# Dense products of constant tiles on TensorE before and in the opening of two attentions

**Profiler page.** How to read it: one execution, slowest core, us unless ns; L and a number is a source line. 1 busy time by engine, 2 the same in 40 slices (tenths; PEclk the granted TensorE clock), 3 DMA queues, 4 the chain that set the end, 5 groups by cost and what they waited for, 6 DMA issues and landing times. The chain is left out here.

```text
span 1477.3 us, 32112 instructions
## 1 busy us (share of the span) xinstructions
PE 1376.4 (93%) x10628; PEld 1028.3 (70%) x10628; DVE 980.2 (66%) x1909; ACT 727.1 (49%) x1243; POOL 252.2 (17%) x497
## 2 busy tenths in 40 slices
PE   5968999999899999999978799999899999999998
PEld 4855656666577665665657688888778878778886
DVE  5756788888523788888859666766656555475555
ACT  2322677777522377777743155545423432344444
POOL 4100112222110112322224211101312121000000
PEclk9985999999999599999998799999999998899999
DMA  8995567877476467777732100000000000000000
GB/s 279 380 375 172 143 176 192 202 193 187 116 230 213 99 160 185 194 189 191 198 98 86 33 1 1 0 0 1 1 1 1 0 1 0 1 15 29 14 29 29
DMA packets 103723, 163.14 MB, mean 110 GB/s; under 512 B 11424, under 2 KB 54048, under 8 KB 102368
## 3 DMA queue, kind: packets, MB, share of 16 engines
q1 hardware_dynamic: 102752, 161.29, 38.8%
q0 software_dynamic: 896, 0.92, 0.3%
HBM read 94.01 MB, written 67.63 MB: 109 GB/s over the span
## 5 line engine op out<-in xcount | busy, mean ns | idle before, releaser
L870 DVE TENSOR_REDUCE block_max<-bank 128x4 f32<-128x512 f32 x640 | 408.1, 683 | 98.5 <-PE bank L927 97.5
L844 ACT ACTIVATE attn_probs<-bank 128x512 f32<-128x512 f32 x640 | 348.2, 597 | 193.5 <-PE bank L927 191.0
L1294 PE MATMUL bank<-xt_sb,expert_parts_sb 128*128 128x512 f32 (+1 forms) x1536 | 367.7, 399 | 3.9 <-POOL tail_ones L1425 2.3
L1294 PEld LDWEIGHTS bank<-xt_sb,expert_parts_sb 128*128 128x128 f32 x1536 | 288.3, 189 | 72.5 <-POOL tail_ones L1425 2.4
L934 PE MATMUL bank<-k,q 48*128 48x512 f32 (+3 forms) x1024 | 314.9, 404 | 25.1 <-PEq L277 14.5
L947 PE MATMUL bank<-q,k 49*128 49x512 f32 (+3 forms) x1024 | 302.2, 373 | 3.6 <-DMA q<-q_parts 1.7
L1304 ACT ACTIVATE spare<-bank,ffn_bias 128x512 f32<-128x512 f32 x256 | 176.2, 690 | 221.0 <-PE bank L1294 205.5
L1313 DVE SCALAR_TENSOR_TENSOR spare<-spare,ffn_share 128x512 f32<-128x512 f32 x224 | 166.9, 756 | 116.7 <-ACT spare L1304 116.2
L947 PEld LDWEIGHTS bank<-q,k 49*128 49x128 f32 x1024 | 166.0, 194 | 102.4 <-ACT attn_probs L844 88.7
L927 PE MATMUL bank<-later,pick 64*128 64x128 bf16 (+2 forms) x1280 | 204.6, 244 | 0.0
L934 PEld LDWEIGHTS bank<-k,q 48*128 48x128 f32 x1024 | 171.9, 199 | 44.7 <-DVE block_max L870 23.5
(11 more groups left out here) (135 smaller groups left out, 1456.2 us busy)
## 6 DMA issues: line engine op xcount, KB each, us to landing
k<-k_parts SPq DMA_DIRECT2D x128, 192.0 KB, 3.6
q<-q_parts SPq DMA_DIRECT2D x128, 192.0 KB, 3.8
attn_v<-v_ones SPq DMA_DIRECT2D x64, 256.0 KB, 4.0
weighed<-attn_raw SPq DMA_DIRECT2D x64, 256.0 KB, 2.0
q_parts<-qkv_out_parts SPq DMA_DIRECT2D x16, 512.0 KB, 5.4
k_parts<-qkv_out_parts SPq DMA_DIRECT2D x16, 512.0 KB, 4.8
v_ones<-qkv_v SPq DMA_DIRECT2D x8, 1024.0 KB, 6.2
spare<-weighed SPq DMA_DIRECT2D x32, 256.0 KB, 4.1
```

The source lines that it names most:

```text
L844: act.activation(probs[r % 2][:, u, :], exp_bank[exp_bank_of(r, u)][:, :], ACT.Exp, scale=SCALE).then_inc(s_exp_read, 1)
L870: dve.tensor_reduce(out, blocks, AX.X, ALU.max).then_inc(s_max_read, 1)
L1294: mm = pe.matmul(self.unit_bank[u % 4][:, :], self.sh.expert_parts[wi][:, k, e, m * P:(m + 1) * P], self.sh.xt[:, xi, k, bass.ds(S * b, S) ...
```

**Old kernel.**

| what | before |
|---|---|
| median of 3 runs | 1473.81 us |
| the profiled execution, its own time | 1478.88 us |
| span of its trace | 1477.3 us |
| PE busy | 1376.4 us (93%) |
| DVE busy | 980.2 us (66%) |
| ACT busy | 727.1 us (49%) |
| mean granted clock of TensorE | 0.94 |
| L870, maximum of a unit on DVE | 640 times, mean 683 ns |
| L844, exponential of a unit on ACT | 640 times, mean 597 ns |

**Reference program.**

```python
def _causal_attn(q, k, v):
    scale = 1.0 / math.sqrt(q.shape[-1])
    scores = jnp.einsum('bthd,bshd->bhts', q, k) * scale
    t = q.shape[1]
    mask = jnp.tril(jnp.ones((t, t), dtype=bool))
    scores = jnp.where(mask, scores, -jnp.inf)
    attn = jax.nn.softmax(scores, axis=-1)
    return jnp.einsum('bhts,bshd->bthd', attn, v)
...
qkv = x @ Wqkv_w.T + Wqkv_b
...
ctx = _causal_attn(q, k, v)
ctx_c = ctx.reshape(b, s, d).transpose(0, 2, 1)
conv_out = jax.lax.conv_general_dilated(ctx_c, conv_w, window_strides=(1,), padding=[(1, 1)],
                                        dimension_numbers=('NCH', 'OIH', 'NCH')) + conv_b[None, :, None]
q2 = conv_out.transpose(0, 2, 1).reshape(b, s, NUM_HEADS, HEAD_DIM)
ctx2 = _causal_attn(q2, k, v)
out = ctx2.reshape(b, s, d) @ out_w.T + out_b
```

**Change tried.** A helper multiplies two constant tiles (128 rows, 128 columns of weights, 512 moving columns, bf16) into a bank that nothing reads at that time. It is called 40 times behind the last product of the projection, 10 times behind that of the convolution, and once behind each of the 20 units of maxima with which either attention begins.

```diff
+def keep_warm(pe, sh, bank, count):
+
+    for _ in range(count):
+        pe.matmul(bank[:, :], sh.pick[:, 0, :], sh.later[:, :].unsqueeze(1).broadcast_to([P, 512 // P, P]), start=True, stop=True)
...
@@ project_qkv, tensor
                 each_batch(pe, step)
+                pe.wait_ge(s_const, CONSTS + 4 * TILES)
+                keep_warm(pe, sh, ln.banks[0], 40)
...
@@ attention, tensor
                 pe.wait_ge(s_loaded[0], 16 * heads.COUNT)
                 for u in range(UNITS):
                     units(None, (0, 0, u))
+                    keep_warm(pe, sh, pv_bank, 1)
                 pe.wait_ge(s_loaded[1], 16 * heads.COUNT)
                 for u in range(UNITS):
                     units(None, (1, 1, u))
+                    keep_warm(pe, sh, pv_bank, 1)
...
@@ convolve, tensor
                 each_batch(pe, step)
+                keep_warm(pe, sh, sh.psum[0], 10)
```

**Predicted.** It took PE at half clock to bound some 19 us in each attention; full clock saves 7 to 9 each, about 16 together: 1473.8 - 16 = 1458 us, range 1451 to 1469.

**Outcome.** The kernel now needs 2.0% more time.

The kernel became slower. The changed kernel takes 1506.55 us (median of 4 runs, 1504.22 to 1508.79) and the kernel before, run beside it, 1472.94 us; the ratio is 1.0197, 95% interval 1.0168 to 1.0226.

The account below looks back on a forecast made before the run.

Parts of the forecast that it names:

- The clock is low from 115 to 150 and from 478 to 512, and the attentions' first groups are bound by it: Attention openings: clock about half; 131 to 150 and 493 to 512 us PE-bound, some 19 us each.
- 7 to 9 each: First groups of both attentions: at full clock each 19 us stretch shrinks by 7 to 9 us, about 16 together.
- The 40 products behind the projection and the 10 behind the convolution fit in pauses: Before the attentions: forty take 8.5 us, ending near 109 in the pause to 114.8; ten take 2.1 in 3 us.
- the clock will probably fall again in the rest of the first pause: Before attention 1: in the 6 us left after the forty products the clock probably falls again.
- One product per unit makes the prologue (the 20 units of maxima that open an attention) no longer: Attention openings: PE needs 0.6 to 0.7 us a unit at full clock, no more than DVE's 0.68 us reduction.
- Its products should restore the clock before group 0: Attention openings: dense products among the units bring full clock before group 0; if it falls again there, only 4 to 6 us remain.
- On the slower side, 12 us and 1486 us, with 1.1 us a unit: Both openings, clock not lifted: units 1.1 us instead of 0.8, adding 12 us, 1486 us; chance of slower 0.05.

**Why the prediction was wrong.**

**The main cause.** A product of 128 rows behind each of the 40 units of maxima made each unit take 1.6 us instead of 0.8, which is 16.1 and 15.4 us in the two attentions, together 31.5 of the 33.6 us by which the kernel became slower. The clock that it was to lift stayed at 0.50 (in attention 2 it fell to it 2 us after the first unit). Units work in alternate halves of TensorE's rows and overlap; a product over all rows stops that. The number that shows it: with the same 512 columns over only the 64 rows of one half the kernel took 1474.59 us beside 1476.17 for the kernel before, and with 128 rows written to the same two banks as those half products 1501.97 beside 1474.84.

The Trainium skill's page "TensorEngine Tiling (Array Packing)", section "Key Properties", says that a change of tiling mode, unlike a change of tile, drains TensorE. By that rule the trace agrees: a product of 128 rows among 64-row units left about 0.4 us a unit unexplained by columns, and one of 64 rows cost nothing. No run here separates this from a second reading, that the next unit's weights cannot be loaded while a product occupies all rows.

Point by point:

- *The clock is low from 115 to 150 and from 478 to 512, and the attentions' first groups are bound by it.* Right. In the one run with four products behind each unit the clock was 1.00 in the first groups, and the first 20 exponentials of the two attentions were begun within 14 us, where the kernel before took 21 and 22. That is 7 and 8 us, as forecast (7 to 9 each); of it 5.0 and 7.8 us were left in the time of the program behind either opening.
- *The 40 products behind the projection and the 10 behind the convolution fit in pauses, and the clock will probably fall again in the rest of the first pause.* Right on the time: with these 50 alone the kernel took 1476.64 us beside 1476.17. The fall came later than was thought. With the 50 alone it came at 113.9, 1.1 us before the first unit, and in the changed kernel at 114.6, 0.3 us behind it.
- *One product per unit makes the prologue (the 20 units of maxima that open an attention) no longer, since PE then needs 0.6 to 0.7 us a unit at full clock.* This step failed first. It added columns as if the rest of the unit stayed overlapped. In the changed kernel's short stretch at full clock in attention 2 two successive products start at 491.94 and 492.79, so a unit with its product takes 0.85 us, above DVE's 0.69. With four products behind each unit, at full clock throughout, a unit of attention 2 takes 32.1 / 20 = 1.6 us, and less three products of 0.21 us still 1.0.
- *Its products should restore the clock before group 0.* This step failed too. PE was full from 116 on and the clock stayed at 0.50 to about 165.8. It was not that constant tiles can't lift it: 20 of them in one burst ahead of the first unit lifted it in 3.2 us, and four per unit lifted it in attention 1 and held it through the prologue of attention 2. One per unit, with all the 48- and 64-row work between, did not; why one is too few is not shown.
- *On the slower side, 12 us and 1486 us, with 1.1 us a unit.* The condition, that the products don't lift the clock, came true, and the term for it was too small: a product was taken to add 0.3 us to a unit, from its columns alone, and it added 0.8. With the product cut to 128 columns a unit of attention 1 took 26.5 / 20 = 1.3 us, so about half of the 0.8 is columns (0.4) and about half is the lost overlap (0.4), which was not in the sum.

The Trainium skill's page "TensorE: Matmul & The Clock Gate", section "Part 1: The HAM clock gate (the "warmup" mystery)", says that the clock follows how busy TensorE has been recently and that activity releases the throttle. If busy is read as a full PE row of the profile, the trace disagrees: PE was full from 492 to 541 in windows of 2 us and the clock was 0.50 from 493.5 on. What the clock followed in its place, these runs do not show.

**What to carry to other kernels.**

Before placing filler work on TensorE, look whether the neighbours run in separate parts of the array: a filler over the whole array serialises them and costs more than its columns, while one in a free part may cost next to nothing (0.3 us for 20 products of 64 rows here). A busy PE row is no evidence that the clock will rise; look for a stretch of the same mixture in the trace. And set the gain against the price with the clock already up: in the one run with four products behind each unit, full clock in the first groups was worth 13 us, and the two openings grew by 38.

**What was not expected of the hardware.**

- The clock fell at about 493.5 while PE had been full for 2 us and had paused for less than 1 us before; with only the products behind projection and convolution it fell 4.3 us after the units of attention 2 began, and with 20 products ahead of the units 4 us after the first unit of attention 1. So the units of maxima, of 48- and 64-row products, did not hold the clock even where it was up.
- Products of constant tiles, the weights with two ones in each of 64 columns and zeros elsewhere, the moving tile of zeros and -1e30, hold the clock at 1.00 (102 to 110.7) and raise it (burst at 114.8, 0.99 in the window 118 to 120).
- The clock came back 19 us after the first exponential of attention 1 in the kernel before and in the changed one, 13 us after it with products of 64 rows, and in attention 2 of the kernel with 20 products ahead of the units 34 us after it. What set the moment is not shown, and at half clock it is worth several us.
- A product of 64 rows and 512 columns behind each unit took almost no time in the opening 20 units: 16.7 us against 16.4 at the same clock of 0.50, although PE's busy time in 114 to 131 grew from 14.66 to 16.08 us.
